# A gated feed-forward kernel: the gate-up product held in the up projection's PSUM bank instead of SBUF

### Which function is being tuned?

```python
logits = x @ gate_w.T
scores = softmax(logits)
topk_w, topk_i = top_k(scores, 2)
topk_w = topk_w / (topk_w.sum(-1) + 1e-20) * 2.5
combine = zeros((T, 8)).at[arange(T)[:, None], topk_i].set(topk_w)
g = silu(einsum('td,edf->etf', x, w_gate)) * einsum('td,edf->etf', x, w_up)
expert_out = einsum('etf,efd->etd', g, w_down)
y = einsum('te,etd->td', combine, expert_out)
return y + (silu(x @ sw_gate) * (x @ sw_up)) @ sw_down
```

### What does the change do?

The product of gate and up is written over the up product, in its PSUM bank, and the tensor hid in SBUF goes; only the last unit's product is put into a tensor of its own in SBUF. The rounded copy and the residue read the product from the bank. So up(m) now waits for the residue of unit m-2 (lo_done) in place of its product (hid_done). The two residues that POOL made are made by VectorE: that of unit 13 ahead of routing, that of unit 26 ahead of the last product, while unit 25's returns to its usual place after hid(26). The waits that guarded hid's buffers go. Not shown: the semaphore, the list and the helper that told the two POOL residues apart are removed with them.

```diff
@@ -302,13 +293,6 @@
                 nc.gpsimd.tensor_copy(bd[:, :, :, DH], m8.to_broadcast([R2, 2 * NB, H2]))
                 nc.gpsimd.tensor_tensor(bd[:, :, :, 0:DH], v2[:].rearrange("r b (j h d) -> r (b j) h d", j=2, h=H2),
                                         m8[:, :, :, None].to_broadcast([R2, 2 * NB, H2, DH]), ALU.mult).then_inc(v2_ready, 1)
-
-            def hidden_low(m):
-
-                pool.wait_ge(hi_done, m + 1)
-                pool.wait_ge(down_done, m - 3)
-                nc.gpsimd.tensor_tensor(hid_lo[:, m % 4, :], hid[:, m % 3, :], hid_hi[:, m % 4, :].bitcast(F32),
-                                        ALU.subtract).then_inc(pool_lo, 1)
 
             pool.wait_ge(ld_xf, 16)
             pool.wait_ge(ld_ob, 16)
@@ -333,8 +317,6 @@
                                             ALU.mult).then_inc(scaled, 1)
                 for c in SPLIT_AT.get(m, []):
                     weights_low(c)
-                if m - 1 in POOL_LOW:
-                    hidden_low(m - 1)
                 if m == 0:
                     block_keys(1)
                 if m == 3:
@@ -404,7 +386,7 @@
                 act.wait_ge(hid_done, m + 1)
                 if m >= 4:
                     act.wait_ge(down_done, m - 3)
-                nc.scalar.copy(hid_hi[0:wc, m % 4, :], hid[0:wc, m % 3, :]).then_inc(hi_done, 1)
+                nc.scalar.copy(hid_hi[0:wc, m % 4, :], up_ps[m % 2][0:wc, :]).then_inc(hi_done, 1)
 
             def ctxT_copy(t):
                 r = ATT_ROWS[t]
@@ -446,7 +428,7 @@
                     xrT_copy(m // NCH)
             for h, cols in enumerate(HALVES):
                 act.wait_ge(last_hid, h + 1)
-                nc.scalar.copy(last_hid_hi[:, cols], hid[:, LAST % 3, cols]).then_inc(last_hi, 1)
+                nc.scalar.copy(last_hid_hi[:, cols], last_hid_sb[:, cols]).then_inc(last_hi, 1)
 
 
         @block.vector
@@ -607,18 +589,15 @@
                 else:
                     dve.wait_ge(silu_done, m + 1)
                 dve.wait_ge(up_done, m + 1)
-                if m >= 3:
-                    dve.wait_ge(hi_done, m - 2)
-                    wait_low(dve, m - 3)
                 s = (sc if c >= NSH else sg)[0:wc, m % 3, :]
-                nc.vector.tensor_tensor(hid[0:wc, m % 3, :], s, up_ps[m % 2][0:wc, :], ALU.mult).then_inc(hid_done, 1)
+                nc.vector.tensor_tensor(up_ps[m % 2][0:wc, :], up_ps[m % 2][0:wc, :], s, ALU.mult).then_inc(hid_done, 1)
 
             def hidden_low(m):
                 wc = width(m % NCH)
                 dve.wait_ge(hi_done, m + 1)
                 if m >= 4:
                     dve.wait_ge(down_done, m - 3)
-                nc.vector.tensor_tensor(hid_lo[0:wc, m % 4, :], hid[0:wc, m % 3, :],
+                nc.vector.tensor_tensor(hid_lo[0:wc, m % 4, :], up_ps[m % 2][0:wc, :],
                                         hid_hi[0:wc, m % 4, :].bitcast(F32), ALU.subtract).then_inc(lo_done, 1)
 
             def hidden_last():
@@ -626,13 +605,11 @@
                 m, s = LAST, LAST % 3
                 dve.wait_ge(scaled, 2 * NEXP)
                 dve.wait_ge(up_done, m + 1)
-                dve.wait_ge(hi_done, m - 2)
-                wait_low(dve, m - 3)
                 for cols in HALVES:
-                    nc.vector.tensor_tensor(hid[:, s, cols], sc[:, s, cols], up_ps[m % 2][:, cols], ALU.mult).then_inc(last_hid, 1)
+                    nc.vector.tensor_tensor(last_hid_sb[:, cols], up_ps[m % 2][:, cols], sc[:, s, cols], ALU.mult).then_inc(last_hid, 1)
                 for h, cols in enumerate(HALVES):
                     dve.wait_ge(last_hi, h + 1)
-                    nc.vector.tensor_tensor(last_hid_lo[:, cols], hid[:, s, cols], last_hid_hi[:, cols].bitcast(F32),
+                    nc.vector.tensor_tensor(last_hid_lo[:, cols], last_hid_sb[:, cols], last_hid_hi[:, cols].bitcast(F32),
                                             ALU.subtract).then_inc(last_lo, 1)
 
             def finish(g):
@@ -673,6 +650,7 @@
             for m in range(2 * NCH):
                 g, c = divmod(m, NCH)
                 if m == NCH:
+                    hidden_low(m - 1)
                     route(1)
                 if m == NCH + 2:
                     finish(0)
@@ -692,16 +670,15 @@
                 if m == 9:
                     normalise([7], 7)
                 if m == LAST:
+                    hidden_low(m - 1)
                     hidden_last()
                     break
-                if m == LAST - 1:
-                    hidden_low(m - 1)
                 hidden(m)
                 if m == NCH - 2:
                     xT_low(1)
                 if m == NCH - 1:
                     route_sub(1)
-                if m not in (0, NCH, LAST - 1):
+                if m not in (0, NCH):
                     hidden_low(m - 1)
                 if m == 0:
                     queries()
@@ -782,7 +759,7 @@
                 if m == 1:
                     pe.wait_ge(logit_read, 1)
                 if m >= 2:
-                    pe.wait_ge(hid_done, m - 1)
+                    pe.wait_ge(lo_done, m - 1)
                 product(up_ps[m % 2][0:wc, :], c, slice(P, P + wc), g, up_done)
 
             def down(m):
@@ -806,7 +783,7 @@
 
                 c = m % NCH
                 wc = width(c)
-                wait_low(pe, m)
+                pe.wait_ge(lo_done, m + 1)
                 nc.tensor.matmul(down_ps[:, :], w_hi[0:wc, c, 2 * P:3 * P], hid_lo[0:wc, m % 4, :],
                                  start=False, stop=(c == NCH - 1)).then_inc(down_done, 1)
```

More of the change, by code:

```diff
@@ L54 @@
 LAST = 2 * NCH - 1
-POOL_LOW = [NCH - 1, LAST - 1]
 LN_EPS = 1e-5
@@ L165, in build @@
         sc = sb("sc", [P, 3, GT])
-        hid = sb("hid", [P, 3, GT])
+        last_hid_sb = sb("last_hid_sb", [P, GT])
         hid_hi = sb("hid_hi", [P, 4, GT], F32R)
@@ L210, in build @@
         hid_done, hi_done, lo_done, down_done = sem("hid_done"), sem("hi_done"), sem("lo_done"), sem("down_done")
-        pool_lo = sem("pool_lo")
         last_hid, last_hi, last_lo = sem("last_hid"), sem("last_hi"), sem("last_lo")
@@ L226, in width @@
             return NARROW if c == NSH - 1 else P
[L228 to L233, removed]
         def scaled_before(m):
```

### Where does the old version spend its time?

The page is one execution under the profiler, slowest core; times in us unless marked ns, Lnnn a source line. Parts: engine busy times, 40 slices in busy tenths (PEclk is TensorE's granted clock), DMA queues, the critical chain, the costliest instruction groups (busy, mean ns, idle before and its releaser), DMA issues.

```text
span 126.8 us, 1569 instructions
## 1 busy us (share of the span) xinstructions
PE 106.7 (84%) x479; PEld 75.3 (59%) x479; DVE 85.2 (67%) x177; ACT 65.8 (52%) x123; POOL 58.3 (46%) x60
## 2 busy tenths in 40 slices
PE   0009990399999999999999997999999999999860
PEld 0009860245566664899898675886455556877540
DVE  0386899982076779649847678898844444479972
ACT  3013492057454759994051534785866666555130
POOL 0363969002153539025874599240133334666540
PEclk9999999655579999999999999999999999999997
DMA  2898920000000000000000000000200000000002
GB/s 70 276 407 313 341 89 0 0 0 3 0 0 0 5 0 3 0 0 0 5 0 0 0 0 0 8 0 3 83 0 0 0 0 0 0 0 5 0 0 83
DMA packets 2632, 5.36 MB, mean 42 GB/s; under 512 B 432, under 2 KB 1712, under 8 KB 2624
## 3 DMA queue, kind: packets, MB, share of 16 engines
q1 hardware_dynamic: 2192, 4.42, 9.9%
q10 hardware_dynamic: 432, 0.85, 1.9%
HBM read 4.74 MB, written 0.52 MB: 42 GB/s over the span
## 4 chain that ended last, share of the span: by engine, by line
PE 63%; DVE 18%; DMA 6%; issue 5%; POOL 4%; ACT 1%; ACTq 1%; DVEq 0%; POOLq 0%
PE bank L760 9%; PE bank L756 8%; PE bank L762 7%; PE bank L761 7%; PE bank L803 7%; DMA attw_sb<-attw 6%; PE bank L882 5%; PE bank L840 4%; DVE hid_lo L621 3%; PE bank L810 3%; PE bank L860 3%; DVE xr L486 2%; DVE ldif L516 2%; DVE lp L518 2%; POOL w_lo L289 1%
## 5 line engine op out<-in xcount | busy, mean ns | idle before, releaser
L332 POOL TENSOR_TENSOR sc<-sg,spread 128x512 f32<-128x512 f32 x22 | 29.2, 1328 | 36.5 <-ACT sg L400 36.5
L400 ACT ACTIVATE sg<-bank 128x512 f32<-128x512 f32 (+1 forms) x28 | 16.7, 597 | 18.2 <-PE bank L762 18.2
L760 PE MATMUL bank<-xT_hi,w_hi 128*128 128x512 f32 (+1 forms) x56 | 25.8, 461 | 0.0
L621 DVE TENSOR_TENSOR hid_lo<-hid,hid_hi 128x512 fp32r<-128x512 f32 (+1 forms) x25 | 22.1, 888 | 3.4 <-ACT hid_hi L407 3.4
L762 PE MATMUL bank<-xT_hi,w_lo 128*128 128x512 f32 (+1 forms) x56 | 23.1, 413 | 0.0
L761 PE MATMUL bank<-xT_lo,w_hi 128*128 128x512 f32 (+1 forms) x56 | 23.0, 410 | 0.0
L614 DVE TENSOR_TENSOR hid<-sc,bank 128x512 f32<-128x512 f32 x21 | 14.3, 681 | 11.7 <-POOL sc L332 11.6
L289 POOL TENSOR_TENSOR w_lo<-w,w_hi 128x384 fp32r<-128x384 f32 x13 | 13.7, 1064 | 12.9 <-ACT w_hi L358 12.9
L407 ACT CAST hid_hi<-hid 128x512 fp32r<-128x512 f32 (+1 forms) x27 | 16.7, 620 | 4.0 <-DVE hid L614 4.0
L381 ACT COPY spread<-bank 128x512 f32<-128x512 f32 x22 | 12.6, 585 | 10.4 <-PE bank L756 10.3
L760 PEld LDWEIGHTS bank<-xT_hi,w_hi 128*128 128x128 f32 (+1 forms) x56 | 11.1, 198 | 5.2 <-issue 2.7
(11 more groups left out here) (118 smaller groups left out, 162.3 us busy)
## 6 DMA issues: line engine op xcount, KB each, us to landing
w<-wall SPq DMA_DIRECT2D x2, 768.0 KB, 11.1
w<-wall SPq DMA_DIRECT2D x1, 576.0 KB, 10.3
attw_sb<-attw ACTq DMA_DIRECT2D x1, 571.0 KB, 7.5
outT<-xrT SPq DMA_DIRECT2D x4, 128.0 KB, 1.8
c_sb<-c SPq DMA_DIRECT2D x1, 486.5 KB, 8.1
w<-wall SPq DMA_DIRECT2D x1, 384.0 KB, 8.9
xr<-x_tiles SPq DMA_DIRECT2D x1, 256.0 KB, 3.9
xr<-x_tiles ACTq DMA_DIRECT2D x1, 192.0 KB, 5.9
```

Of the source, the lines that this page charges most:

```text
L332: nc.gpsimd.tensor_tensor(sc[:, m % 3, :], sg[:, m % 3, :], spread[:, c - NSH, :], ALU.mult).then_inc(scaled, 1)
L400: nc.scalar.activation(sg[0:wc, m % 3, :], gate_bank(m)[0:wc, :], ACT.Silu).then_inc(silu_done, 1)
L621: nc.vector.tensor_tensor(hid_lo[0:wc, m % 4, :], hid[0:wc, m % 3, :], hid_hi[0:wc, m % 4, :].bitcast(F32), ALU.subtract).then_inc(lo_done, 1)
L760: nc.tensor.matmul(dst, wh, xT_hi[:, g, :], start=True, stop=False)
```

### How long did it take before?

| | |
|---|---|
| median of 3 runs | 129.15 us |
| lowest, highest | 124.53, 129.88 us |
| profiled execution, first to last instruction | 126.8 us |
| mean granted TensorE clock in it | 0.941 |
| busy PE, VectorE (DVE), ScalarE (ACT), POOL | 106.7, 85.2, 65.8, 58.3 us |
| matmuls | 479 |

### What did the forecast say?

TensorE was taken to set the pace, with slack on VectorE. Losses of 6 us (second group), 1 (boundary) and 3 (first group), less 1 at the tail, summed to +9 us: 138 us, range 131 to 146.

### What happened to the run time?

Run time went up by 12.6%.

The changed kernel took 139.69 us (median of 4 runs, 138.99 to 151.26) against 128.99 us before (median of 4 runs, 124.53 to 129.88): slower. The recorded ratio is 1.1258, 95% interval 1.1131 to 1.1386. That ratio is taken against the quickest runs of before, near 124 us, which hardly have TensorE's stretch at half clock (mean granted clock 0.99); the two profiles compared here both have it (mean granted clock 0.941 before, 0.938 after), and between their spans, 126.8 and 137.9 us, lie 11.1 us.

A forecast was written before the change was run, and what follows sets the result against it.

The forecast's parts named there:

- the expert units of the second group: Second group's eleven expert units: up products stall on residues, about 6 us lost.
- the boundary between the groups: Between the groups: unit 13's residue now precedes routing on VectorE, delaying its first step and TensorE by 1 us.
- the first group: First group, where VectorE also serves attention: an allowance of 3 us lost.
- the tail: End of the kernel: 1 us given back, for residues free of POOL.
- The cause: At up(m): it waits for unit m-2's residue, issued after unit m-1's product, so for unit m-1's whole scaling chain.
- The stall of the last units: Ahead of up in units of 2.1 us: a 3.6 us chain, stall counted twice, gives 0.75 us a unit.
- 0.3 to 0.5 us: Ahead of up in second-group units already longer than 2.1 us: a smaller stall of 0.3 to 0.5 us each.
- The 5 us of VectorE's work: VectorE's residues: a PSUM operand makes 25 of them 0.2 us faster each, 5 us, but little on TensorE's path.

### Why was the prediction right in direction and size, and where its terms missed?

The prediction was 138 us, on a sum of 9 us of loss: 6 in the expert units of the second group, 1 at the boundary between the groups, 3 in the first group, less 1 at the tail. The measured time is 139.69 us, and the two profiled executions differ by 11.1 us: 5.95, 3.2, 4.1 and 0.2 before the first up product, less 2.4. That the total came so near is partly luck: the boundary and the first group were put too low, the gain of the tail too low as well, and the 6 us came out by two errors that cancel.

**The cause was right.** A unit is gate, up and down of one chunk. The change makes TensorE's up product of unit m wait until VectorE has made the residue of unit m-2, and VectorE issues that residue behind the product of unit m-1, which waits for POOL's scaling. Putting this wait alone into the kernel before, with the product kept in SBUF, gave units of 2.87 us at the end, as the changed kernel has, against 2.10 before, and a span of 142.7 us, of which 5.1 us were a second half-clock stretch; the rest, 137.6, is nearly the changed kernel's 137.9. Removing the wait's effect in either of two ways brought the units back: issuing the residue ahead of the next product gave 2.1 to 2.2 us a unit (132.19 us in the quickest of four runs, 138.22 in the median, with lower granted clocks), a third up bank in the second group gave 2.10 us a unit and 132.26 us in all.

**The stall of the last units was sized right.** Forecast were 0.75 us a unit, as a chain of 3.6 us from the end of gate to the end of the residue has to fit into a unit of 2.1 us in which a stall counts twice. Measured: 2.87 - 2.10 = 0.77 us. It alternates, 0.3 and 0.7 us of idle TensorE, with units of 2.66 and 3.1 us. The idle time averages only 0.5 us because it is counted from the modelled end of the matmul before (0.40 us, where the next can start after 0.23), and the first matmul behind a gap holds the next back 0.34 us in place of 0.23.

**The average over the expert units of the second group hid two regimes.** Forecast were 0.3 to 0.5 us also for the units that carry the products that spread the combine weights, 6 us in all. Units 17 to 27 lost 5.95 us, but units 18 to 21 lost nothing (8.27 us late at unit 17, 8.26 at unit 21) and the last six 5.26. In units 18 to 21 the period is 3.35 us and a spread product stands between gate and up, so up comes about 3.9 us after the gate product of the unit before ended, and a chain of 3.6 us gives no stall. The 0.3 to 0.5 us fit the mean period, (3.6 - 2.74)/2 = 0.43, which no unit has. The last unit erred the other way: of the 5.26 us, 1.71 arose at its up product, which waited 1.43 us, as no down product stands between it and the up product before (1.39 us apart in the kernel before). The two errors cancelled.

**The boundary was mis-sized: 1 us forecast, 3.2 measured, and for another reason.** Routing did begin later behind the residue of unit 13, but its comparison fell from 1.40 to 0.42 us with POOL's residue no longer beside it (with the wait alone, where POOL still made that residue, it took 1.40), and that paid the delay back: TensorE waited 0.20 us for the combine weights before and not at all after. The 3.2 us are waits of up products on residues that stand behind other work. Up of unit 13 waited 2.05 us, for a residue behind the low part of the second group's tokens:

```profile
82.91 0.58 ACT L344 CAST xT_hi<-bank 128x512 fp32r<-128x512 f32 x1
...
83.52 0.69 DVE L473 TENSOR_TENSOR xT_lo<-bank,xT_hi 128x512 fp32r<-128x512 f32 x1 [1.35 <-ACT xT_hi L344]
84.13 0.68 DVE L600 TENSOR_TENSOR hid_lo<-bank,hid_hi 128x512 fp32r<-128x512 f32 x1
...
84.87 0.50 PE L737 MATMUL bank<-xT_hi,w_hi 128*128 128x512 f32 x1 [2.05 <-DVE hid_lo L600]
```

With the residue issued ahead of the product, and so ahead of this low part, up of unit 13 began 2.77 us after that of unit 12, in place of 4.86 in the changed kernel and 3.46 before. Up of unit 16 waited 1.16 us, for a residue whose rounded copy stood behind the copy of the combine weights on ScalarE:

```profile
94.06 0.58 ACT L356 CAST combT<-bank 16x512 fp32r<-16x512 f32 x1 [1.23 <-PE bank L720]
94.55 0.57 ACT L389 CAST hid_hi<-bank 128x512 fp32r<-128x512 f32 x1
...
95.15 0.69 DVE L600 TENSOR_TENSOR hid_lo<-bank,hid_hi 128x512 fp32r<-128x512 f32 x1 [1.14 <-ACT hid_hi L389]
...
95.89 0.47 PE L737 MATMUL bank<-xT_hi,w_hi 128*96 128x512 f32 x1 [1.16 <-DVE hid_lo L600]
```

**The first group was an allowance, 3 us forecast, 4.1 measured.** Some 0.6 us of it is a longer half-clock stretch (17.07 us against 13.65) and not a wait. The rest arose mainly at the up products of units 2, 7, 11 and 12, which waited 0.94, 0.66, 0.57 and 0.57 us for residues.

**The tail was mis-sized: 1 us given back by forecast, for residues free of POOL, 2.4 measured, and those residues are not all of it.** From the last up product to the end it took 9.9 us before and 7.5 after. The residues of units 24 and 25 took 1.64 us each before, while POOL worked, and unit 26's product stood behind them; the last two before the final unit took 0.7 us each after. But with the wait alone, residues still in SBUF and one of them still POOL's, the tail took 7.5 us too: there as in the changed kernel the last up product is held until unit 25's residue is made, and less is left to do behind it. With the third bank, where this product does not wait, the tail took 8.0 us, which puts what the quicker residues give by themselves at up to 1.9 us.

**The 5 us of VectorE's work that the forecast took off the path were real and bought little.** VectorE's residue fell from 888 to 685 ns, as expected from the product's time, but the up products did not wait for it before, and only the tail and routing got shorter. With the wait alone, and the residue's operands still in SBUF, its mean fell to 766 ns as well: in most of the last units it then ran while POOL was idle.

The Trainium skill, page "Perfetto Trace Analysis", section "Matmuls", advises rotating independent groups of matmuls through PSUM banks so that emptying one overlaps with the next group's matmuls. The traces agree and add the length of the overlap: two banks were enough at 2.10 us a unit while the product emptied the bank; when it stayed until the residue, behind the next unit's product, two gave 2.87 us and three 2.10.

### What carries over to other kernels?

A result written in place over its accumulator lengthens the hold of the bank up to its last reader; count the whole chain from the matmul to that reader, in the order in which each engine issues its work, and compare it with the time that the rotation of banks gives. If the last reader stands behind a later unit's work on its own queue, move it ahead of that or give one more bank, before counting what the shorter instructions save. Work out the stall for each regime of the loop and not from its mean period, and look at the boundaries, where other work stands in the same queues.

### What did the runs show of the hardware?

A subtraction on VectorE with both operands in SBUF can slow down beside POOL's work, and one with an operand in PSUM did not. In the kernel before, from 108 to 120 us:

```profile
L621 DVE TENSOR_TENSOR hid_lo<-hid,hid_hi 128x512 fp32r<-128x512 f32 x5 | 7.2, 1453 | 0.0
...
112.16 1.30 POOL L332 TENSOR_TENSOR sc<-sg,spread 128x512 f32<-128x512 f32 x1 [0.44 <-ACT sg L400]
112.36 1.64 DVE L621 TENSOR_TENSOR hid_lo<-hid,hid_hi 128x512 fp32r<-128x512 f32 x1
```

The four residues that began during a scaling by POOL took about 1.6 us each; the one that began ahead of a scaling (109.89 and 110.06) took 0.68, and that scaling 1.66 in place of 1.30. In the kernel with the residue ahead of the next product, a residue that reads PSUM ran wholly beside a scaling and neither grew:

```profile
117.42 1.30 POOL L316 TENSOR_TENSOR sc<-sg,spread 128x512 f32<-128x512 f32 x1 [1.37 <-ACT sg L382]
117.86 0.69 DVE L600 TENSOR_TENSOR hid_lo<-bank,hid_hi 128x512 fp32r<-128x512 f32 x1 [1.01 <-ACT hid_hi L389]
```

The Trainium skill, page "SBUF — State Buffer", section "Who interferes with whom", says that a VectorE instruction with two SBUF inputs contends with a GpSimd instruction that reads SBUF, as its second input comes through a shared read interface, and that one with at most one SBUF input, outside the modes that use two ports, does not; by these rows, 1.64 us against 0.69, the trace agrees.

Writing the product into PSUM in place of SBUF cost VectorE 14 ns of 681, and with its input in PSUM ScalarE's cast for the rounded copy took 586 ns in place of 620 (618 with the wait alone, where the input stayed in SBUF).

The gaps that the change puts into TensorE's work near the boundary were followed by a second stretch at the lower clock in two of the runs profiled, the kernel with the wait alone (13.65 us long, 5.1 us lost) and the one with the residue moved ahead (6.8 us, 2.3 us lost), and by none in the profile of the changed kernel, which idles there nearly as long as the first of them. Runs at lower granted clocks exist of the latter two as well (151.26 us at 0.863, and 141.99 and 142.38 us at 0.866), but without a profile. Why it came in some runs and not in others stays open.
